# Attention maxima over 128 rows, and a written table of places for jobs and output groups

## The chip, the cores and the metric

One Trainium2 chip; the program runs on 8 cores, each with its own 256 of the 2,048 tokens as queries. A core has five engines that run side by side and wait for each other by semaphores: TensorE (matmuls, from a queue of weight loads and matmuls), VectorE, ScalarE, GpSimd and SyncE (here the issuer of all DMAs). The metric is the device time of the slowest core in microseconds.

## The reference

A transformer block on `x` (2048 x 256): self-attention, cross-attention on `ctx` (1601 x 192), and a GEGLU feed-forward, each on a layer norm and added to `x`.

```python
def _attn(xq, xc, Wq, Wk, Wv, Wo, bo):          # 16 heads of 64
    q, k, v = (xq @ Wq), (xc @ Wk), (xc @ Wv)   # each split into heads
    scores = jnp.einsum('bnhd,bshd->bhns', q, k) * scale
    attn = jax.nn.softmax(scores, axis=-1)
    out = jnp.einsum('bhns,bshd->bnhd', attn, v).reshape(B, N, HEADS * D_HEAD)
    return out @ Wo + bo
...
x = _attn(_ln(x, g1, b1), _ln(x, g1, b1), Wq1, Wk1, Wv1, Wo1, bo1) + x
x = _attn(_ln(x, g2, b2), context, Wq2, Wk2, Wv2, Wo2, bo2) + x
x = _geglu_ff(_ln(x, g3, b3), Wp, bp, Wf, bf) + x
```

All in fp32. `_geglu_ff` is `a * gelu(gate) @ Wf + bf`, with `a, gate` the halves of `x @ Wp + bp`.

## The kernel before

**Units.** A unit is a pair of heads: units 0 to 7 belong to the first attention (layer 0), 8 to 15 to the second (layer 1). A unit has one step for each tile of 128 keys, 16 in layer 0 and 13 in layer 1. `STEPS` (from `schedule` and `unit_jobs`) is one list that every engine walks through: a step may have a tile, a list of jobs, and a `copy_out`. Before unit 0 stands a start of single jobs without tiles (norm, transposition, the first projections and maxima), and between unit 7 and unit 8 another such stage.

**A tile.** TensorE makes its scores (`scores`, L528 and L534): for each head a matmul of the keys' high and low parts against the queries' high part, and one of the high part and a row of ones against the queries' low part and the negative row maximum. ScalarE takes the exponential (`exp`, L738) into one of four `probs` buffers (`RING`), GpSimd adds it to `sums` (L501), and TensorE multiplies it by the values (`weighted_values`, L548), one head in each half of the columns. An exponential waits until the tile four before it has been used by `weighted_values` and added by GpSimd. In this kernel `weighted_values` runs at a step's end for all tiles that are behind, when two of them are, and at a `copy_out` (the first step of the next unit); the tile of the step itself joins the list after that. I call such a run an output group.

**Jobs.** Beside its own tiles, unit u prepares unit T = u + 1: `q` and `k` 0 to 3 (projections; four key chunks of 512 or some 400 keys), eight `max` jobs (chunk `n // 2`, query tile `n % 2`), `row` (the row maxima, turned and sent by DMA into the queries' low part), `v` (values of a later quarter of the heads), and `sum` and `y` of unit u - 1 (denominator and output projection), `ctx` (transposes of the context) and splits of weights (`wk`, `wv`, `ff`) that are VectorE's alone. The work jobs share two PSUM banks inside the units and take them in turn; a job waits until its bank's last user has been read (`taken`). A max job is two matmuls, one for each head, into two of three banks; VectorE reduces each (L864), and TensorE waits for `max_taken` before it writes a bank again.

**Keys.** After a `k` job ScalarE copies each head's 64 rows, rounded, into `k_both` (L775, then `hi_ready`), VectorE writes the low part into the other 64 rows (L927, then `taken`), and SyncE copies the high part into `k_one`. `q_hi` holds the queries' high part twice, in both halves of the rows. The maxima use the 64 rows of the high part alone (L565 to L567).

**VectorE's order.** It doesn't follow the list quite: in each step it first takes the maxima, then the key splits that were left over from earlier steps (`late`), then the step's other jobs; the step's own key splits are left over to the next one.

**The end.** In unit 15 VectorE splits the feed-forward weights in twelve pieces (`ff`, L849 and L851), one in each step from 0 to 11, beside `sum` and `y` of unit 14 (steps 1 and 4). Then come sum, output, norm and the feed-forward (L712 and L693).

Of the kernel before, what the change touches and what calls it, by code (L numbers as in the profile page):

```python
# [11 lines left out]
P = 128  # L12
# [87 lines left out]

def unit_jobs(u):

    layer, T = layer_of(u), u + 1
    S = LAYERS[layer].steps
    slots = [[] for _ in range(S)]
    ahead = T < UNITS
    within = ahead and layer_of(T) == layer
    Q = {0: 1, 1: 1, 2: 2, 3: 2, 4: 3, 5: 3, 10: 6, 11: 6, 12: 7, 13: 7}.get(u)
    if within:
        for n, t in enumerate(range(3, 11) if layer == 0 else range(2, 10)):  # L110
            slots[t].append(max_job(T, n))
        slots[0].append(("q", T))
        slots[12 if layer == 0 else 10 if Q is not None else 11].append(("row", T))
    if ahead:
        for j, t in enumerate((1, 3, 5, 7) if layer == 0 else (0, 2, 3, 5)):
            slots[t].append(("k", T, j))
    if u > 0 and u != PAIRS:
        slots[12 if layer == 0 else 1 if T == UNITS else 10].append(("sum", u - 1))
        slots[14 if layer == 0 else 4 if T == UNITS else 12].append(("y", u - 1))
    if Q is not None:  # L120
        jobs = [("v", Q, n) for n in range(LAYERS[layer].value_jobs)]
        half = len(jobs) - len(jobs) // 2
        for job, t in zip(jobs[half:] if u % 2 else jobs[:half], (9, 11, 13, 15) if layer == 0 else (7, 8, 9, 11)):
            slots[t].append(job)
    if 1 <= u <= 4:
        slots[14].append(("ctx", 2 * u - 2))
        slots[15].append(("ctx", 2 * u - 1))
    wv = {2: 2, 4: 3, 6: 4, 7: 5, 10: 6, 12: 7}.get(u)
    if wv is not None:
        slots[0] += [("wv", wv), ("load_wv", wv + 1)]  # L130
    if u + 2 < UNITS:
        slots[10].append(("wk", u + 2))
    if u + 3 < UNITS:
        slots[1].append(("load_qk", u + 3))
    if u > 0 and T < UNITS:
        slots[S - 1].append(("load_wo", T))
    if u == UNITS - 2:
        slots[2].append(("load_ff",))
    if T == UNITS:
        for k in range(FF_PIECES):  # L140
            slots[k].append(("ff", k))
    return slots
# [99 lines left out]
def xattn_block(nc, x, ctx, cols, bias, wqk, wv, wo, wp, wf, out):  # L242
# [5 lines left out]
    with stack:  # L248
# [256 lines left out]
        def _(pe):  # L505
# [48 lines left out]
            def max_pair(job):  # L554
# [111 lines left out]
            for step in STEPS:  # L666
# [8 lines left out]

                if len(behind) == 2 or step.copy_out is not None:
# [44 lines left out]
        def _(act):  # L721
# [82 lines left out]
            for step in STEPS:  # L804
                if step.tile is not None:
                    exp(*step.tile)
                for job in step.jobs:
                    job_part(job)
# [12 lines left out]
        def _(dve):  # L821
# [153 lines left out]
            late = []  # L975
            for step in STEPS:
                maxima = [job for job in step.jobs if job[0] == "max"]
                for job in maxima:
                    job_part(job)
                if maxima or step.tile is not None:  # L980
                    for job in late:
                        job_part(job)
                    late = []
                for job in step.jobs:
                    if job[0] == "k":
                        late.append(job)
                    elif job[0] != "max":
                        job_part(job)
# [67 lines left out]
```

## Time and profile before

| | |
|---|---|
| runs | 607.07, 609.89, 672.46 us; median 609.89 |
| the profiled execution | 608.31 us; span of its slowest core 606.2 us (cores 602.2 to 606.2) |
| busy on that core | TensorE 560.2 us (92%), VectorE 384.1, ScalarE 291.5, GpSimd 290.3 |
| mean granted clock of TensorE | 0.971 of 2.4 GHz |

The span is from the first to the last instruction of the program on a core; the 2.1 us beside it lie around that. An engine's busy time is the union of its instructions' durations. For TensorE that says less than for the others, since its matmuls overlap and their ends are modelled: what a matmul costs is read from the starts. A line of the views in order of time has the start, the length of the merged stretch, the engine, the line of the kernel, the operation, the tensors (out <- in), the shape (rows x columns of the array, then the moving operand) and the count; in brackets the idle time before it and what ended it.

### The profile page before, as it was taken

The page shows a single profiled execution, that of the slowest core. Times are in us where ns is not written, and L with a number is a line of the kernel's source. Part 1 is how long each engine was busy: PE and PEld are TensorE (multiplying, and loading weights), DVE is VectorE, ACT ScalarE, POOL GpSimd, SP SyncE. Part 2 cuts the span into 40 slices and gives each one's busy share as a digit, 9 for nine tenths or more (in the row PEclk, how much of TensorE's full clock was granted, in tenths as well). Part 3 has the DMA queues.
Part 4 walks back from the last instruction along what each step waited for, and adds up shares of the span by engine and source line. Part 5 has one row for each costly group of instructions (what it writes and reads, how often), then busy time and mean ns, then how long its engine had stood idle before and what let it go on. Part 6 is the DMA issues. An engine that isn't in the chain of part 4 may idle for free.

```text
span 606.2 us, 9636 instructions; the slowest of 8 cores (602.2 to 606.2 us)
## 1 busy us (share of the span) xinstructions
PE 560.2 (92%) x3550; PEld 410.9 (68%) x3550; DVE 384.1 (63%) x671; ACT 291.5 (48%) x558; POOL 290.3 (48%) x228
## 2 busy tenths in 40 slices
PE   1689999999999999999999889999999999999468
PEld 1558676777767777676677676667776777666357
DVE  5875836658375673838644437587575847588944
ACT  1525546464554645545463444646464555544231
POOL 5420665545455554556681006575554636477300
PEclk9999999999999999999999869999999999999859
DMA  8421202022021311203100203213030302080000
GB/s 226 127 49 53 72 18 69 21 62 52 10 70 28 69 36 35 64 10 87 44 15 2 68 0 73 54 36 90 11 73 9 73 10 56 23 248 11 1 1 18
DMA packets 21052, 31.40 MB, mean 52 GB/s; under 512 B 3085, under 2 KB 13454, under 8 KB 20750
## 3 DMA queue, kind: packets, MB, share of 16 engines
q1 hardware_dynamic: 21006, 30.79, 19.6%
q8 instruction: 29, 0.48, 0.3%
q14 instruction: 17, 0.14, 0.1%
HBM read 15.53 MB, written 0.26 MB: 26 GB/s over the span
## 4 chain that ended last, share of the span: by engine, by line
PE 84%; DVE 8%; ACT 4%; DMA 2%; issue 2%; SPq 0%; DVEq 0%
PE attn_out L548 18%; PE work L603 13%; PE work L616 12%; PE scores L528 12%; PE max_scores L566 9%; PE scores L534 8%; PE work L653 2%; DMA v_sb<-x 2%; PE scores L616 2%; PE work L627 2%; PE max_scores L712 2%; PE work L645 1%; DVE part_max L864 1%; DVE xn_hi L849 1%; DVE xn_lo L851 1%
## 5 line engine op out<-in xcount | busy, mean ns | idle before, releaser
L501 POOL TENSOR_TENSOR sums<-sums,probs 128x512 f32<-128x512 f32 (+1 forms) x194 | 250.4, 1291 | 138.1 <-ACT probs L738 132.3
L738 ACT ACTIVATE probs<-scores 128x512 f32<-128x512 f32 (+1 forms) x232 | 136.5, 598 | 126.6 <-PE scores L534 121.7
L864 DVE TENSOR_REDUCE part_max<-max_scores 128x1 f32<-128x512 f32 (+2 forms) x256 | 149.2, 627 | 59.6 <-PE max_scores L566 57.6
L528 PE MATMUL scores<-q_hi,k_both 128*128 128x256 f32 (+1 forms) x464 | 134.6, 313 | 0.0
L548 PE MATMUL attn_out<-probs,v_sb 128*64 128x256 f32 (+1 forms) x928 | 126.2, 391 | 0.4 <-ACT probs L738 0.3
L534 PE MATMUL scores<-q_lo,k_one 65*128 65x256 f32 (+1 forms) x464 | 120.7, 283 | 0.7 <-DMA q_lo<-max_rows 0.7
L528 PEld LDWEIGHTS scores<-q_hi,k_both 128*128 128x128 f32 (+1 forms) x464 | 87.2, 188 | 48.1 <-issue 29.5
L775 ACT CAST k_both<-work 64x512 fp32r<-64x512 f32 (+2 forms) x122 | 64.9, 532 | 52.3 <-PE work L603 51.4
L534 PEld LDWEIGHTS scores<-q_lo,k_one 65*128 65x128 f32 (+1 forms) x464 | 87.4, 188 | 2.0 <-issue 0.9
L927 DVE TENSOR_TENSOR k_both<-work,k_both 64x512 fp32r<-64x512 f32 (+2 forms) x122 | 76.6, 628 | 19.0 <-ACT k_both L775 16.6
L548 PEld LDWEIGHTS attn_out<-probs,v_sb 128*64 128x64 f32 (+1 forms) x928 | 56.9, 136 | 42.8 <-issue 15.6
L501 POOL TENSOR_TENSOR sums<-probs 128x512 f32<-128x512 f32 x16 | 21.0, 1312 | 117.8 <-ACT probs L738 117.8
L566 PE MATMUL max_scores<-k_both,q_hi 64*128 64x512 f32 (+2 forms) x256 | 65.7, 481 | 6.1 <-ACT k_both L775 3.3
L787 ACT COPY v_sb<-work 128x512 f32<-128x512 f32 (+1 forms) x51 | 29.1, 573 | 55.9 <-PE work L616 55.8
L927 DVE TENSOR_TENSOR q_lo<-work,q_hi 64x256 fp32r<-64x256 f32 x30 | 12.6, 421 | 58.0 <-ACT q_hi L780 57.8
L566 PEld LDWEIGHTS max_scores<-k_both,q_hi 64*128 64x128 f32 x256 | 26.7, 189 | 27.8 <-ACT k_both L775 5.7
L616 PE MATMUL work<-w_v_parts,xn_hi 128*128 128x256 f32 x232 | 42.7, 286 | 0.0
L603 PE MATMUL work<-xn_hi,w_k 128*128 128x512 f32 x116 | 38.6, 414 | 0.0
L932 DVE RECIPROCAL sum_recip<-work 128x256 f32<-128x256 f32 x14 | 24.6, 1758 | 19.0 <-PE work L645 19.0
L616 PEld LDWEIGHTS work<-w_v_parts,xn_hi 128*128 128x128 f32 x232 | 33.6, 189 | 2.2 <-issue 2.2
L603 PE MATMUL work<-ctx_hi,w_k 128*128 128x400 f32 (+1 forms) x64 | 25.6, 400 | 0.0
L603 PEld LDWEIGHTS work<-xn_hi,w_k 128*128 128x128 f32 x116 | 19.7, 189 | 7.9 <-issue 5.3
(136 smaller groups left out, 654.7 us busy)
## 6 DMA issues: line engine op xcount, KB each, us to landing
k_one<-k_both SPq DMA_DIRECT2D x64, 128.0 KB, 2.3
k_one<-k_both SPq DMA_DIRECT2D x48, 100.0 KB, 2.2
w_qk<-wqk SPq DMA_DIRECT2D x16, 256.0 KB, 3.6
v_sb<-x SPq DMA_DIRECT2D x4, 512.0 KB, 9.5
w_v<-wv SPq DMA_DIRECT2D x8, 256.0 KB, 3.9
w_o<-wo SPq DMA_DIRECT2D x16, 128.0 KB, 2.1
v_sb<-wp SPq DMA_DIRECT2D x1, 2048.0 KB, 10.2
k_one<-k_both SPq DMA_DIRECT2D x16, 100.5 KB, 2.3
```

The lines of the kernel that those rows point to most:

```text
L501: nc.gpsimd.tensor_tensor(acc, probs[0:rows, (g - 1) % RING, :] if t == 1 else acc, probs[0:rows, g % RING, :], ALU.add).then_inc(sums_add ...
L528: nc.tensor.matmul(dst, k_both[b][a][:, cut], q_hi[b][a][:, :], start=True, stop=False)
L534: last = nc.tensor.matmul(dst, k_one[b][a][:, cut], q_lo[b][:, a, :], start=False, stop=True)
L548: last = nc.tensor.matmul(out_bank[a * HALF:(a + 1) * HALF, 0:QUERIES], v_sb[0:m, Q % 2, t, col:col + HALF], probs[0:m, g % RING, a * QUER ...
L566: nc.tensor.matmul(max_banks[n % 3][:, 0:width], q_hi[T % 2][a][rows, i * P:(i + 1) * P], k_both[T % 2][a][rows, start:start + width], sta ...
L603: last = nc.tensor.matmul(work[:, 0:width], w_k[0:rows, part, :], src[0:rows, start:start + width], start=(n == 0), stop=(n == len(terms) ...
L616: last = nc.tensor.matmul(work[0:m, (t % 2) * QUARTER:(t % 2 + 1) * QUARTER], src[0:rows, t * P:t * P + m], w_v_parts[Q % 2][0:rows, part, :],
L738: nc.scalar.activation(probs[0:m, g % RING, :], score_banks[g % 2][0:m, :], ACT.Exp, scale=SCALE).then_inc(probs_ready, 1)
L775: last = nc.scalar.copy(k_both[T % 2][a][rows, start:start + width], work[rows, 0:width])
L787: nc.scalar.copy(v_sb[0:m, Q % 2, 2 * n:2 * n + tiles, :], work[0:m, 0:tiles * QUARTER].rearrange("p (t n) -> p t n", n=QUARTER)).then_inc ...
L864: nc.vector.tensor_reduce(part_max[:, a * Q_TILES + i, j:j + 1], max_banks[n % 3][:, 0:width], AX.X, ALU.max).then_inc(max_taken, 1)
L927: last = nc.vector.tensor_tensor(lo, work_of(job)[rows, 0:width], hi.bitcast(FP32), ALU.subtract)
```

## The change

Three edits. The maxima take all 128 rows of `k_both` and `q_hi`, so that the low part of the keys is in them; for that they wait for `taken` of the key chunk, in place of `hi_ready`. The steps of each unit's jobs come from a table, `PLACES`, in which `pv` also says where an output group runs (the rule of two tiles goes, the one at a `copy_out` stays). And VectorE walks through the jobs in the order of the list, without `late`. The start and the stage between the layers keep their lists. The table may name `exp` as a place for the exponential; no line of it does, so exponentials stay first in a step.

```diff
+PLACES = {}
+for _u in (0,):
+    PLACES[_u] = ("k0 q", "pv", "m0 k1 qk pv", "m1", "v0 m2 k2 k3 pv", "m3 v1", "m4 v2", "m5 pv",
+        "m6", "", "m7", "pv", "pv wk", "row", "pv", "v3")
+for _u in (1, 2, 3, 4, 5, 6,):
+    PLACES[_u] = ("wv q k0", "k1", "m0 k2 pv", "m1 k3 v0 qk", "m2", "pv m3 pv", "", "m4", "pv m5",
+        "v1 m6", "v2", "m7", "sum wk pv row", "ctx0", "pv ctx1", "wo v3 y")
+for _u in (7,):
+    PLACES[_u] = ("", "k0", "k1", "pv k2", "", "k3 pv", "", "pv", "wk qk pv", "pv", "sum", "",
+        "pv wv", "", "wo y", "")
+for _u in (8, 9,):
+    PLACES[_u] = ("k0 q", "k1 m0", "k2 pv", "m1 k3", "", "m2 pv", "m3 pv m4 qk", "m5", "m6 m7",
+        "wk", "sum pv row", "pv", "y wo")
+for _u in (10, 11, 12, 13,):
+    PLACES[_u] = ("k0 wv q", "m0", "k1", "qk m1 k2", "pv m2", "m3 v0", "m4 k3 v1 m5 pv", "m6 sum",
+        "m7", "wk v2 pv", "row pv", "wo", "v3 y")
+for _u in (15,):
+    PLACES[_u] = ("ff0 ff1 ff2 ff3 sum", "ff4", "pv", "ff5", "", "y", "", "ff6 pv", "ff7", "pv",
+        "ff8", "", "ff9 ff10 ff11 pv")
...
                 if i == 0:
-                    pe.wait_ge(hi_ready, COUNTS.split["k", T, j] + 1)
+                    pe.wait_ge(taken(("k", T, j)), uses["k", T, j])
                 for a in range(2):
...
-                    rows = slice(a * HALF, (a + 1) * HALF)
-                    nc.tensor.matmul(max_banks[n % 3][:, 0:width], q_hi[T % 2][a][rows, i * P:(i + 1) * P],
-                                     k_both[T % 2][a][rows, start:start + width],
+                    nc.tensor.matmul(max_banks[n % 3][:, 0:width], q_hi[T % 2][a][:, i * P:(i + 1) * P],
+                                     k_both[T % 2][a][:, start:start + width],
                                      start=True, stop=True).then_inc(max_ready, 1)
...
+                    elif job[0] == "pv":
+                        for tile in behind:
+                            weighted_values(*tile)
+                        behind = []
-                if len(behind) == 2 or step.copy_out is not None:
+                if step.copy_out is not None:
                     for tile in behind:
                         weighted_values(*tile)
                     behind = []
...
-            late = []
             for step in STEPS:
-                maxima = [job for job in step.jobs if job[0] == "max"]
-                for job in maxima:
+                for job in step.jobs:
                     job_part(job)
-                if maxima or step.tile is not None:
-                    for job in late:
-                        job_part(job)
-                    late = []
-                for job in step.jobs:
-                    if job[0] == "k":
-                        late.append(job)
-                    elif job[0] != "max":
-                        job_part(job)
```

(The tuples of the table, one string for each step, are set in fewer lines here. Unit 14 has the lines of units 8 and 9, with `lff`, the loads of the feed-forward, at the end of step 2.) A word of the table that has no job in a unit gives none: `ctx` is there in units 1 to 4, `wv` in units 2, 4, 6, 7, 10 and 12, `v` where a quarter's values are due, `m`, `q` and `row` where the next unit is of the same layer. Before, `unit_jobs` placed the eight maxima in steps 3 to 10 (layer 1: 2 to 9), one in each, the key chunks in steps 1, 3, 5 and 7 (layer 1: 0, 2, 3 and 5), `sum` in step 12 (10) and `y` in step 14 (12).

## Rows read from the trace of the kernel before

**Rows 1.** Page, parts 1 and 4: busy time, and the chain that ended last.

```profile
PE 560.2 (92%) x3550; PEld 410.9 (68%) x3550; DVE 384.1 (63%) x671; ACT 291.5 (48%) x558; POOL 290.3 (48%) x228
...
PE 84%; DVE 8%; ACT 4%; DMA 2%; issue 2%; SPq 0%; DVEq 0%
```

**Rows 2.** Waits of TensorE (line waited for: us in total, times, longest us).

```profile
PE work L653 <- issue: 2.5, 7, 0.6
PE max_scores L566 <- DVE part_max L864: 2.2, 5, 0.9
```

**Rows 3.** TensorE in order of time, unit 4 (start us, us, instruction, count).

```profile
206.75 0.28 PE L528 MATMUL scores<-q_hi,k_both 128*128 128x256 f32 x1
206.87 0.28 PE L534 MATMUL scores<-q_lo,k_one 65*128 65x256 f32 x1
207.08 0.50 PE L566 MATMUL max_scores<-k_both,q_hi 64*128 64x512 f32 x2
207.51 1.08 PE L548 MATMUL attn_out<-probs,v_sb 128*64 128x256 f32 x8
208.52 0.39 PE L528 MATMUL scores<-q_hi,k_both 128*128 128x256 f32 x1
208.75 0.28 PE L534 MATMUL scores<-q_lo,k_one 65*128 65x256 f32 x1
...
209.20 0.49 PE L566 MATMUL max_scores<-k_both,q_hi 64*128 64x512 f32 x2
209.62 0.73 PE L603 MATMUL work<-xn_hi,w_k 128*128 128x512 f32 x2
210.19 0.63 PE L603 MATMUL work<-xn_lo,w_k 128*128 128x512 f32 x2
210.66 0.62 PE L603 MATMUL work<-xn_hi,w_k 128*128 128x512 f32 x2
```

**Rows 4.** TensorE in order of time, end of unit 15.

```profile
565.21 1.47 PE L645 MATMUL scores<-probs,ones 128*64 128x256 f32 x12
566.51 0.60 PE L645 MATMUL scores<-sums,ones 128*64 128x256 f32 x4
```

**Rows 5.** TensorE in order of time, unit 10.

```profile
415.40 0.45 PE L566 MATMUL max_scores<-k_both,q_hi 64*128 64x400 f32 x2
415.78 0.45 PE L603 MATMUL work<-ctx_hi,w_k 128*128 128x400 f32 x1
416.07 0.35 PE L603 MATMUL work<-ctx_lo,w_k 128*128 128x400 f32 x1
416.25 0.34 PE L603 MATMUL work<-ctx_hi,w_k 128*128 128x400 f32 x1
```

**Rows 6.** VectorE's groups by shape: the maxima of layer 1 (busy us, mean ns; idle).

```profile
L864 DVE TENSOR_REDUCE part_max<-max_scores 128x1 f32<-128x400 f32 x96 | 50.3, 569 | 14.4 <-PE max_scores L566 13.5
```

**Rows 7.** The start in order of time: TensorE, ScalarE, VectorE.

```profile
34.41 1.05 PE L603 MATMUL scores<-xn_hi,w_k 128*128 128x512 f32 x2
36.72 0.50 PE L566 MATMUL max_scores<-k_both,q_hi 64*128 64x512 f32 x2 [1.26 <-ACT k_both L775]
...
42.13 0.50 PE L566 MATMUL max_scores<-k_both,q_hi 64*128 64x512 f32 x2 [1.26 <-ACT k_both L775]
...
35.50 1.17 ACT L775 CAST k_both<-scores 64x512 fp32r<-64x512 f32 x2 [4.37 <-PE scores L603]
...
38.58 1.39 DVE L927 TENSOR_TENSOR k_both<-scores,k_both 64x512 fp32r<-64x512 f32 x2
```

**Rows 8.** Stretches around the stage between the layers (stretch, length, busy by engine, PEclk).

```profile
338.00:341.40 3.40, 2.63 (x17) 2.00 (x16) 0.94 (x3) 2.35 (x6) 0.00 (x0) 1.00 0.36 112
342.90:360.00 17.10, 15.39 (x55) 12.13 (x55) 6.55 (x14) 3.86 (x7) 0.00 (x0) 0.50 0.08 20
```

**Rows 9.** VectorE in order of time, unit 15.

```profile
550.99 1.76 DVE L932 RECIPROCAL sum_recip<-work 128x256 f32<-128x256 f32 x1 [1.10 <-PE work L645]
...
572.87 1.75 DVE L932 RECIPROCAL sum_recip<-scores 128x256 f32<-128x256 f32 x1
```

More of the change, by code:

```diff
@@ L98, in max_job @@
     return ("max", T, n // Q_TILES, n % Q_TILES)
+VALUE_WORK = {0: 1, 1: 1, 2: 2, 3: 2, 4: 3, 5: 3, 10: 6, 11: 6, 12: 7, 13: 7}
+PLACES = {}
+for _u in (0,):
+    PLACES[_u] = (
+        "k0 q",
+        "pv",
+        "m0 k1 qk pv",
+        "m1",
+        "v0 m2 k2 k3 pv",
+        "m3 v1",
+        "m4 v2",
+        "m5 pv",
+        "m6",
+        "",
+        "m7",
+        "pv",
+        "pv wk",
+        "row",
+        "pv",
+        "v3",
+    )
+for _u in (1, 2, 3, 4, 5, 6,):
+    PLACES[_u] = (
+        "wv q k0",
+        "k1",
+        "m0 k2 pv",
+        "m1 k3 v0 qk",
+        "m2",
+        "pv m3 pv",
+        "",
+        "m4",
+        "pv m5",
+        "v1 m6",
+        "v2",
+        "m7",
+        "sum wk pv row",
+        "ctx0",
+        "pv ctx1",
+        "wo v3 y",
+    )
+for _u in (7,):
+    PLACES[_u] = (
+        "",
+        "k0",
+        "k1",
+        "pv k2",
+        "",
+        "k3 pv",
+        "",
+        "pv",
+        "wk qk pv",
+        "pv",
+        "sum",
+        "",
+        "pv wv",
+        "",
+        "wo y",
+        "",
+    )
+for _u in (8, 9,):
+    PLACES[_u] = (
+        "k0 q",
+        "k1 m0",
+        "k2 pv",
+        "m1 k3",
+        "",
+        "m2 pv",
+        "m3 pv m4 qk",
+        "m5",
+        "m6 m7",
+        "wk",
+        "sum pv row",
+        "pv",
+        "y wo",
+    )
+for _u in (10, 11, 12, 13,):
+    PLACES[_u] = (
+        "k0 wv q",
+        "m0",
+        "k1",
+        "qk m1 k2",
+        "pv m2",
+        "m3 v0",
+        "m4 k3 v1 m5 pv",
+        "m6 sum",
+        "m7",
+        "wk v2 pv",
+        "row pv",
+        "wo",
+        "v3 y",
+    )
+for _u in (14,):
+    PLACES[_u] = (
+        "k0 q",
+        "k1 m0",
+        "k2 pv lff",
+        "m1 k3",
+        "",
+        "m2 pv",
+        "m3 pv m4 qk",
+        "m5",
+        "m6 m7",
+        "wk",
+        "sum pv row",
+        "pv",
+        "y wo",
+    )
+for _u in (15,):
+    PLACES[_u] = (
+        "ff0 ff1 ff2 ff3 sum",
+        "ff4",
+        "pv",
+        "ff5",
+        "",
+        "y",
+        "",
+        "ff6 pv",
+        "ff7",
+        "pv",
+        "ff8",
+        "",
+        "ff9 ff10 ff11 pv",
+    )
 def unit_jobs(u):
@@ L104, in unit_jobs @@
     S = LAYERS[layer].steps
-    slots = [[] for _ in range(S)]
     ahead = T < UNITS
     within = ahead and layer_of(T) == layer
[L108 to L116, printed above, removed]
@@ L145, in schedule @@
+    return [[job for word in line.split() for job in jobs_of(word)] for line in PLACES[u]]
 def schedule():
@@ L804, in _ @@
             for step in STEPS:
-                if step.tile is not None:
+                if step.tile is not None and ("exp",) not in step.jobs:
                     exp(*step.tile)
                 for job in step.jobs:
-                    job_part(job)
+                    if job[0] == "exp":
+                        exp(*step.tile)
+                    else:
+                        job_part(job)
                 if step.copy_out is not None:
```

62 lines of the change are left out of this document (37 added, 25 removed).

## The prediction

> **What bounds the kernel now.** I read the page first, then TensorE's waits, then TensorE's instructions in order of time, then VectorE's. The page says that TensorE is busy for 92% of the span and carries 84% of the chain that ended last [rows 1]. The waits say that little inside the units makes it wait: 2.5 us before outputs and 2.2 us before maxima that VectorE holds up, over the whole run [rows 2]. So a unit lasts as long as its stream of matmuls takes to issue, and the price of an instruction is the distance from its start to the next start, not its duration (0.28 us, while the next one starts after 0.12).
>
> The reader is to see three kinds of use of the array in [rows 3]. Full matmuls (128 rows, 128 columns) of 256 wide follow each other at 0.12 us, those of 512 at 0.235 (two take 0.47 from 210.19 on). A pair of maxima (64 rows each) stands as one line of two, since both start together; it starts 0.21 after the last full matmul instead of 0.12 (+0.09), the next instruction follows 0.43 or 0.42 later, and where that one is full, its second comes late as well (the two from 209.62 on take 0.57 instead of 0.47: +0.10). An output group (`weighted_values`, 128x64, two column halves side by side) takes 1.01 for eight instructions, and the full matmul behind it is followed after 0.23 instead of 0.12. Without a change of kind, twelve instructions of this shape take 1.30, so 0.217 for two and 0.43 for a tile [rows 4]. A group of two tiles thus costs 0.87 of streaming, 0.09 to enter, 0.14 more inside and at its end, and 0.11 behind it: every change between kinds costs about 0.34 in and out.
>
> The Trainium skill, page TensorEngine Tiling (Array Packing), section Tiling Modes, says that changing the tiling mode drains the TensorE; the rows above agree, at 0.34 us for a column group.
>
> **Part 1, the pairs.** After the change both maxima are full matmuls and stay in the stream. In layer 0 (512 wide) a pair between full matmuls now costs 0.09 + 0.42 + 0.10 = 0.61 and will cost 2 x 0.235 = 0.47: -0.14. A pair followed by an output group costs 0.09 + 0.43 = 0.52 and will cost 0.47 + 0.09, as the group must then enter from the full kind: +0.04. From `unit_jobs` of before, in units 0 to 6 four pairs of eight are of each sort: 28 x 0.14 - 28 x 0.04 = 2.8 us. In layer 1 (400 wide) the pair's next start follows after 0.38, the second full matmul after 0.29 instead of 0.18 [rows 5]: 0.09 + 0.38 + 0.11 = 0.58 becomes 2 x 0.18 = 0.36, so -0.22; before a group 0.47 becomes 0.45. Units 8 to 14 have 39 pairs of the first sort and 17 of the second: 8.6 + 0.3 = 8.9. I round the sum down to 11 us. The eight pairs of the stage between the layers are paced by VectorE's maxima (1.14 a pair, twice the row of [rows 6]) and gain nothing.
>
> **Part 2, the output groups.** Before, a group runs whenever two tiles are behind, and at each unit's end; counted over the steps, runs of the column kind number 124. The table has 98 (a second `pv` in the same step finds nothing left and issues nothing). Two of the 26 lie in unit 15, where VectorE decides, and four were transposes of ctx whose neighbours hide most of the change. 20 x 0.34 = 6.8 us. The work inside the groups is the same. Low bound 10 x 0.34, if a group of four tiles runs into the ring of four `probs`; high bound 24 x 0.34.
>
> **Part 3, the wait for both halves.** `max_pair` now waits until VectorE has made the low halves (`taken`), not until ScalarE has made the high ones (`hi_ready`). In the units the table puts at least one step between a key chunk and its first pair, and score, output and value matmuls cover it. Without that cover it costs one VectorE pass over both heads, 1.39 us [rows 7]. At the start the list of steps is unchanged, and there the cover is missing: chunks 1 and 2 are followed at once by their first pair. Today the chunk's matmuls end, ScalarE casts for 1.17 us, and the pair starts at once, with TensorE idle for 1.26, at both chunks [rows 7]. With the change VectorE's 1.39 comes between. Chunk 3 has a value job between, which ends just as ScalarE does, so 1.39 is bare there too. Three times 1.39 is 4.2; pairs that no longer change the array give back some 0.7: +3.5 us. The rest of the start is one stream of matmuls, so this shifts the end.
>
> **Part 4, the clock behind that wait.** A chunk's turn lasts 42.13 - 36.72 = 5.4 us now [rows 7] and 6.8 with the wait, in which TensorE would be idle for 1.26 + 1.39 = 2.65. In the stage between the layers it was busy for only 2.63 of 3.40 us (modelled ends, so less in truth), and the granted clock then stood at 0.50 for 17.1 us [rows 8]; at the start of before, with half the idle time, it rose to full and stayed. I therefore expect the low level (1.2 GHz) for one such stretch. At half rate the turn's work of 4.1 us becomes 8.3 in a turn of 10.9, so 0.76 of such a stretch is matmuls that take double: 17.1 x 0.76 / 2 = 6.5 us. Bounds 0 and 6.5; nearer the upper, as the gaps are longer than in that stage: +5.
>
> **Part 5, VectorE in order.** The late key splits lose their deferral. A split then holds up the maxima behind it until ScalarE's cast is there, and `max_taken` holds TensorE, since three banks serve two maxima a pair. VectorE has room, as it is busy for 63% of the span [rows 1]. It has none in units 8, 9 and 14, where the table puts four pairs in steps 6 to 8: VectorE needs 4 x 1.14 = 4.6 us, TensorE's three steps 3 x 0.48 + 4 x 0.36 + one group of 0.77 = 3.7; with the backlog of the k3 split I take 1.3 a unit, 3.9. Against it stand waits of before that go, since outputs now stand further behind their sums: 2.5 + part of 2.2 [rows 2]. Net +1; low bound -4 (those of before all go), high bound +9 (one head's split, 0.69, at half of the 28 chunks of layer 0).
>
> **Part 6, the tail.** In unit 15 VectorE splits the feed-forward weights. Before, it stands idle for 1.10 us waiting for the sum, and takes the last reciprocal at 572.87, when TensorE has long been done (566.51 + 0.60) [rows 4, 9]. Four pieces now stand ahead of the sum and fill that gap: -1. The output of unit 14 waits for them, so TensorE stands for 1 to 3 us at step 5; if the clock falls there, its last 11 us of work take up to double: bounds -2 and +6. SP's loads keep their waits, and each still lands long before its use.
>
> **The sum.** The profiled execution took 608.3 us (span 606.2, 2.1 around it), inside the runs shown (607.07 lowest, 609.89 median). 608.3 - 11 - 6.8 + 3.5 + 5 + 1 - 1 = 599.0 us.
>
> **Rivals.** (a) *The clock stays up at the start.* Then the 5 us go: 594. For it: idle stretches of 1.26 did no harm before. Against: the stage between the layers. (b) *VectorE's order becomes the bound* and the kernel is slower: if the first pair of each of 28 layer-0 chunks waited for one head's split, 0.69, that adds 19 us: 618. It is slower than before from 0.33 us a chunk on (9.3 / 28). Against it speaks the step or more between chunk and pair. (c) *Long output groups stop ScalarE.* With four tiles in a group, the next exponential can only start when the group's first tile is used. There are 16 groups of four tiles or more; if each cost one exponential, 0.60, that is 10 us: 609, no change. Against it: scores run two tiles ahead of it, and three more tiles (1.3 us) follow in the group. (d) *The two 64-row maxima really share the array*, so that full rows double them: 128 pairs at 2 x 0.235 instead of 0.235 + 0.1 would add some 17 us to what before costs without part 1, 608.3 + 17 - 6.8 + 8.5 = 627. Both do start together, but the next instruction comes after 0.42, not 0.235, so little is shared. The page TensorEngine Tiling (Array Packing) of the Trainium skill, section Overview, promises up to twice the speed for a contraction of 64 or less, which speaks against this change; the 0.42 does not bear it out.
>
> **Chances.** Forecast 0.50 (its own range 594 to 604), (a) 0.27, (b) 0.08, (c) 0.09, (d) 0.03, none of these 0.03. About 2% is what a measurement of this kernel can tell from no change, so faster means under 596 and slower over 620. Faster: most of (a), 0.22, and a third of the forecast, 0.18: 0.40. Slower: (d), half of (b) and some of the rest: 0.09. Same: 0.51. The range reaches from (a) with the low bounds of parts 2 and 5 in part, 589, to (c), 609.
>
> **What would show it.** Maxima as 128-row matmuls 0.24 or 0.18 apart, with no late start behind them; 98 column groups; between 36 and 52 us waits of maxima for VectorE's k_both of about 2.65; a granted clock of 0.5 in part of 37 to 60; units of layer 0 some 1.1 us shorter and those of layer 1 some 1.5. The prediction is wrong if units don't get shorter (b, c or d), or if the start doesn't get longer.

## The result and the profile after

The changed kernel takes 584.71 us (median; 582.98 to 585.63) beside 608.48 us of the kernel before in the same session: ratio 0.962, 95% interval 0.957 to 0.967. Ratios here and below are of fast runs alone; slower ones, in which one die shows a lower granted clock, are left out. It is faster by 3.8%, where I had forecast 1.5% and a range whose low end was 589. The profiled execution took 585.63 us, its slowest core spans 583.5 (cores 579.6 to 583.5).

The page after, parts 1 and 4, answers to [rows 1]; then TensorE's waits, which answer to [rows 2]:

```profile
PE 535.9 (92%) x3550; PEld 424.8 (73%) x3550; DVE 383.6 (66%) x671; ACT 294.2 (50%) x558; POOL 291.0 (50%) x228
...
PE 84%; DVE 8%; ACT 3%; DMA 2%; issue 2%; SPq 0%; DVEq 0%; ACTq 0%
```

```profile
PE max_scores L697 <- DVE k_both L1064: 7.2, 4, 2.7
...
PE work L784 <- issue: 2.1, 1, 2.1
...
PE max_scores L697 <- DVE part_max L1001: 1.3, 3, 0.7
```

TensorE still bounds the kernel, with 24 us less to do. The waits for VectorE's maxima went from 2.2 to 1.3 and those before outputs from 2.5 to 2.1, of which all 2.1 is the one in unit 15. A new line, 7.2 us for `k_both`, stands almost wholly at the start.

Where the time went is read best by marks: the first score matmul of units 0, 7, 8 and 15 on each core. All later tables have these five stretches, in us, as the median of the eight cores; the start differs by up to 5 us between cores of one run, and its median by 3 us between kernels that share it (after 60.4; e3, e4 and e5, told of below, 57.4 to 58.0). The units differ by 0.2 us at most between cores of after, and of before but for 193.3 on core 6, where the clock fell.

| kernel | start | units 0 to 6 | unit 7 and stage | units 8 to 14 | unit 15 and end | span |
|---|---|---|---|---|---|---|
| before | 53.9 | 243.9 | 57.9 | 190.4 | 57.8 | 604.3 |
| after | 60.4 | 233.6 | 52.2 | 178.0 | 58.0 | 581.8 |
| slowest core, before | 56.1 | 243.9 | 57.9 | 190.4 | 57.9 | 606.2 |
| slowest core, after | 60.8 | 233.6 | 53.0 | 178.0 | 58.2 | 583.5 |

Unit 4 in TensorE's order of time, after; it answers to [rows 3]:

```profile
204.19 0.28 PE L666 MATMUL scores<-q_lo,k_one 65*128 65x256 f32 x1
204.31 0.63 PE L697 MATMUL max_scores<-k_both,q_hi 128*128 128x512 f32 x2
204.78 0.63 PE L734 MATMUL work<-xn_hi,w_k 128*128 128x512 f32 x2
...
205.71 0.63 PE L734 MATMUL work<-xn_hi,w_k 128*128 128x512 f32 x2
206.27 1.08 PE L680 MATMUL attn_out<-probs,v_sb 128*64 128x256 f32 x8
207.28 0.39 PE L660 MATMUL scores<-q_hi,k_both 128*128 128x256 f32 x1
207.50 0.28 PE L666 MATMUL scores<-q_lo,k_one 65*128 65x256 f32 x1
```

The pair enters 0.12 after the score (no 0.09 more), takes 0.47 to the next start, and the two behind it take 0.46 (205.24 less 204.78; before 0.57). The output group still pays: 0.56 for the two instructions ahead of it instead of 0.47, 1.01 inside, 0.22 behind it.

The start, TensorE, ScalarE and VectorE in order of time, after; it answers to [rows 7]:

```profile
34.16 0.63 PE L734 MATMUL scores<-xn_hi,w_k 128*128 128x512 f32 x2
37.48 1.18 PE L697 MATMUL max_scores<-k_both,q_hi 128*128 128x512 f32 x2 [2.69 <-DVE k_both L1064]
...
45.72 0.73 PE L697 MATMUL max_scores<-k_both,q_hi 128*128 128x512 f32 x2 [2.69 <-DVE k_both L1064]
...
52.43 0.73 PE L697 MATMUL max_scores<-k_both,q_hi 128*128 128x512 f32 x2 [1.26 <-DVE k_both L1064]
...
34.83 1.17 ACT L909 CAST k_both<-scores 64x512 fp32r<-64x512 f32 x2 [3.94 <-PE scores L734]
...
36.03 1.39 DVE L1064 TENSOR_TENSOR k_both<-scores,k_both 64x512 fp32r<-64x512 f32 x2 [1.75 <-ACT k_both L909]
```

ScalarE's cast (to 36.00), then VectorE's 1.39, then the pair: TensorE is idle for 2.69 + 2.69 + 1.26 = 6.6 us instead of 1.26 + 1.26.

Stretches with their granted clock (column PEclk), after; the last two answer to [rows 8]:

```profile
37.60:41.00 3.40, 3.40 (x14) 3.21 (x15) 1.29 (x2) 0.00 (x0) 0.00 (x0) 0.50 0.21 48
...
338.00:344.80 6.80, 4.83 (x27) 3.36 (x26) 5.18 (x11) 1.44 (x3) 0.00 (x0) 1.00 0.01 2
344.80:348.20 3.40, 3.40 (x19) 3.40 (x18) 0.00 (x0) 1.20 (x3) 0.00 (x0) 0.50 0.00 1
```

Behind the first wait of 2.69 the clock stands at 1.2 GHz for 3.4 us here; from that wait on it does so on seven of the eight cores, once or twice, for 3.4 to 10.2 us in all, and not at all on core 6. In the stage it stands there for 3.4 us on this core, on three others too, and not at all on four; before, 17.1 us on six cores.

VectorE in unit 15, after; it answers to [rows 9]:

```profile
532.10 1.75 DVE L1069 RECIPROCAL sum_recip<-work 128x256 f32<-128x256 f32 x1
...
550.08 1.75 DVE L1069 RECIPROCAL sum_recip<-scores 128x256 f32<-128x256 f32 x1
```

The idle 1.10 before the first reciprocal is gone.

### The profile page after: what moved, and what is told of

Its sections match the earlier page's. It is cut to its first block, busy times and chain, and to the rows that moved or that the text cites. A ratio compares the mean times of both kernels' runs of the same rounds, so it can differ in the third digit from the quotient of the medians.

```text
span 583.5 us, 9636 instructions; the slowest of 8 cores (579.6 to 583.5 us)
## 1 busy us (share of the span) xinstructions
PE 535.9 (92%) x3550; PEld 424.8 (73%) x3550; DVE 383.6 (66%) x671; ACT 294.2 (50%) x558; POOL 291.0 (50%) x228
## 4 chain that ended last, share of the span: by engine, by line
PE 84%; DVE 8%; ACT 3%; DMA 2%; issue 2%; SPq 0%; DVEq 0%; ACTq 0%
PE attn_out L680 17%; PE work L734 12%; PE work L747 11%; PE max_scores L697 11%; PE scores L660 10%; PE scores L666 9%; DMA v_sb<-x 2%; PE work L784 2%; PE scores L747 2%; PE max_scores L846 2%; PE work L758 2%; DVE k_both L1064 1%; ACT k_both L909 1%; PE work L776 1%; DVE xn_lo L988 1%
## 5 line engine op out<-in xcount | busy, mean ns | idle before, releaser
L660 PE MATMUL scores<-q_hi,k_both 128*128 128x256 f32 (+1 forms) x464 | 132.1, 308 | 0.4 <-ACT probs L872 0.4
L680 PE MATMUL attn_out<-probs,v_sb 128*64 128x256 f32 (+1 forms) x928 | 121.0, 390 | 0.0
L697 PE MATMUL max_scores<-k_both,q_hi 128*128 128x512 f32 (+2 forms) x256 | 81.5, 396 | 10.3 <-DVE k_both L1064 7.2
L680 PEld LDWEIGHTS attn_out<-probs,v_sb 128*64 128x64 f32 (+1 forms) x928 | 59.6, 137 | 39.9 <-issue 11.7
L697 PEld LDWEIGHTS max_scores<-k_both,q_hi 128*128 128x128 f32 x256 | 41.4, 192 | 25.3 <-DVE part_max L1001 8.2
L921 ACT COPY v_sb<-work 128x512 f32<-128x512 f32 (+1 forms) x51 | 29.2, 575 | 42.9 <-PE work L747 42.8
L734 PE MATMUL work<-xn_hi,w_k 128*128 128x512 f32 x116 | 37.4, 405 | 0.0
L1078 DVE TENSOR_TENSOR x_own<-x_own,work 128x512 f32<-128x512 f32 x14 | 9.6, 686 | 25.7 <-PE work L784 25.7
L734 PEld LDWEIGHTS work<-xn_hi,w_k 128*128 128x128 f32 x116 | 21.4, 189 | 4.3
## 6 DMA issues: line engine op xcount, KB each, us to landing
v_sb<-wp SPq DMA_DIRECT2D x1, 2048.0 KB, 10.5
```

The lines of the kernel that those rows point to most:

```text
L660: nc.tensor.matmul(dst, k_both[b][a][:, cut], q_hi[b][a][:, :], start=True, stop=False)
L680: last = nc.tensor.matmul(out_bank[a * HALF:(a + 1) * HALF, 0:QUERIES], v_sb[0:m, Q % 2, t, col:col + HALF], probs[0:m, g % RING, a * QUER ...
L734: last = nc.tensor.matmul(work[:, 0:width], w_k[0:rows, part, :], src[0:rows, start:start + width], start=(n == 0), stop=(n == len(terms) ...
L921: nc.scalar.copy(v_sb[0:m, Q % 2, 2 * n:2 * n + tiles, :], work[0:m, 0:tiles * QUARTER].rearrange("p (t n) -> p t n", n=QUARTER)).then_inc ...
```

## The experiments

The theory behind the prediction has three parts that can be taken apart: what full rows save, what the wait for both halves costs, and what the places and VectorE's order do for that wait. The edits named "rows" and "wait" are the two in `max_pair`; "list order" is VectorE without `late`; "late order" is the one before, with a left-over split taken ahead of a maximum of its own chunk, since with the wait that would else stand for ever, and with list order in steps without a tile. With the old places no maximum stands in a unit ahead of its chunk's split, so in e6 and e10 VectorE's order in the units is that of before.

| kernel | start | units 0 to 6 | unit 7 and stage | units 8 to 14 | unit 15 and end | ratio to before |
|---|---|---|---|---|---|---|
| e10: 64 rows, wait, old places, late order | 60.2 | 275.6 | 55.5 | 212.7 | 57.4 | 1.098 |
| e6: full rows, wait, old places, late order | 58.1 | 271.4 | 53.2 | 207.2 | 57.8 | 1.075 |
| e1: full rows, wait, old places, list order | 58.6 | 265.5 | 52.5 | 202.0 | 57.7 | 1.054 |
| e5: after, late order | 58.0 | 249.7 | 51.8 | 204.1 | 57.6 | 1.029 |
| e3: after, old rule for output groups | 57.4 | 244.6 | 53.1 | 191.3 | 56.4 | 1.002 |
| e11: after, 64 rows, wait | 61.8 | 240.0 | 54.2 | 187.6 | 56.9 | 1.004 |
| e2: after, 64 rows, no wait | 53.7 | 240.0 | 55.6 | 187.5 | 57.1 | 0.989 |
| e9: before, full rows and wait in the stage | 54.8 | 243.9 | 52.9 | 190.3 | 57.4 | 0.994 |
| e4: after, 64 rows in the stage | 57.8 | 233.6 | 54.5 | 178.0 | 58.0 | 0.962 |
| e7: after, another order of the start | 57.5 | 233.6 | 51.8 | 178.0 | 57.9 | 0.960 |
| e8: e7, and the sum earlier in unit 15 | 57.1 | 233.6 | 51.8 | 178.0 | 58.7 | 0.960 |
| e12: after, 64 rows and no wait at the start | 54.1 | 233.6 | 52.9 | 178.0 | 58.1 | 0.957 |

**e1: the rows and VectorE's order without the table.** The kernel before with full rows, the wait, and list order; places and output groups as before.

```diff
-                    pe.wait_ge(hi_ready, COUNTS.split["k", T, j] + 1)
+                    pe.wait_ge(taken(("k", T, j)), uses["k", T, j])
...
-                    rows = slice(a * HALF, (a + 1) * HALF)
...
-            late = []
...
+                for job in step.jobs:
                     job_part(job)
```

> The kernel before with two of the three edits: maxima over 128 rows that wait for both halves, and VectorE in the order of the list; the places of jobs and output groups are those of before. Theory 1 (a change of kind in the array costs what the rows of before show, and full-row maxima keep the granted clock up between the layers): start 61 us, units 0 to 6 together 241 (before 243.9), unit 7 with the stage behind it 53 (before 57.9), units 8 to 14 together 182 (before 190.5), rest 58; span 594. Theory 2 (the gain comes from the table, which puts jobs further behind what they wait for; full rows bring little, and the stage's clock is a matter of where its idle times fall): units as before, the stage 58, span 610.

640.27 us, ratio 1.054 (1.051 to 1.057): slower by 33 us in the units, which neither theory had. Two rows of TensorE's waits, and pairs in units 1 and 10 of e1 in order of time:

```profile
PE max_scores L565 <- issue: 14.8, 14, 2.4
...
PE max_scores L565 <- DVE part_max L863: 7.2, 31, 0.7
```

```profile
109.37 0.28 PE L534 MATMUL scores<-q_lo,k_one 65*128 65x256 f32 x1
109.67 0.50 PE L565 MATMUL max_scores<-k_both,q_hi 128*128 128x512 f32 x1
110.39 0.50 PE L565 MATMUL max_scores<-k_both,q_hi 128*128 128x512 f32 x1 [0.22 <-DVE part_max L863]
...
436.52 0.61 PE L565 MATMUL max_scores<-k_both,q_hi 128*128 128x400 f32 x2 [1.20 <-issue]
```

In unit 1 the second of the pair starts 0.72 after the first instead of 0.235: a key split stands ahead of the reduction that would free its bank. The larger row, 14.8 us, is one wait in each of 14 units, before its first pair. The profile names no releaser for it, but in unit 10 VectorE's split of that chunk ends at 436.43, and the pair starts at 436.52: it is the wait for both halves. TensorE's idle stretches in the units of this core add up to 24.2 us, against 4.3 before. So VectorE's work on the keys becomes a bound here, as in rival (b), and the gain hangs on the places. The other 13 of the 33 us I did not settle; the clock, which falls for 3.4 us at a time in units 0, 8, 12 and 14, has a share in them.

**e6: the same with the late order.**

```diff
...
-                for job in step.jobs:
+                for job in maxima + late:
                     job_part(job)
+                late = [job for job in step.jobs if job[0] == "k"]
...
```

> The kernel before with the first edit alone in the units: maxima over 128 rows that wait for both halves, the old places and groups, VectorE's old order inside the units; only in the steps without a tile does VectorE follow the list. The run with rows and the list's order took 266 and 203 us in units 0 to 6 and 8 to 14, where the kernel before took 244 and 190. If VectorE's order made that loss: 241 and 182 (244 and 190 less the pairs' 2.8 and 8.9), the stage with unit 7 at 53, span 594. If the wait for both halves made it, with places too close behind the key chunks: 260 and 198 or more, span 625 or above.

653.47 us, ratio 1.075 (1.071 to 1.078). TensorE and VectorE in unit 3 of e6:

```profile
149.89 0.28 PE L534 MATMUL scores<-q_lo,k_one 65*128 65x256 f32 x1
151.05 0.73 PE L565 MATMUL max_scores<-k_both,q_hi 128*128 128x512 f32 x2 [0.87 <-DVE k_both L926]
...
148.29 1.29 DVE L863 TENSOR_REDUCE part_max<-max_scores 128x1 f32<-128x512 f32 x2 [0.99 <-PE max_scores L565]
149.60 1.39 DVE L926 TENSOR_TENSOR k_both<-work,k_both 64x512 fp32r<-64x512 f32 x2
```

The split waits behind the maxima and ends at 150.99; the pair that needs it starts at 151.05, 1.16 after the last score. A deferral that cost little while maxima used the high half alone now holds up the first pair of every chunk in layer 0, and of two chunks in four in layer 1: here list order is the better one by 11 us.

**e10: the wait alone.** e6 with the 64 rows of before, so in the units it differs from before in this alone:

```diff
-                    pe.wait_ge(hi_ready, COUNTS.split["k", T, j] + 1)
+                    pe.wait_ge(taken(("k", T, j)), uses["k", T, j])
```

> The kernel before with its 64-row maxima, but each pair waits for both halves of its keys; units in their old places, VectorE's late splits in the units as before. It differs from e6 only in the rows. Theory (the wait for the low halves, with the old places, makes e6's loss, and not the full rows): units 0 to 6 take 270 us or more, units 8 to 14 207 us or more, span 650 to 660, since the pairs of 64 rows cost a few us more than e6's and the stage's low clock comes back. Rival (the full rows themselves cost it): the units stay near before, 244 and 190 us, and the span near 610.

666.99 us, ratio 1.098 (1.092 to 1.103). Its row in TensorE's waits:

```profile
PE max_scores L566 <- DVE k_both L927: 34.7, 31, 2.7
```

Without full rows the loss in the units is 54 us, with them (e6) 44. So the wait makes the loss, and the rows give some 10 of it back; a part of both is the clock, which falls in more units of e10 and e6 than of before.

**e2 and e11: the table with 64 rows.** e2 is the kernel after with `hi_ready` and 64 rows as before; e11 has the 64 rows alone and keeps the wait.

```diff
-                    pe.wait_ge(taken(("k", T, j)), uses["k", T, j])
+                    pe.wait_ge(hi_ready, COUNTS.split["k", T, j] + 1)
...
+                    rows = slice(a * HALF, (a + 1) * HALF)
...
```

> The changed kernel with the first edit undone: maxima over 64 rows that wait for the high half alone; the table and VectorE's order stay. Theory 1: every pair again leaves and enters the stream, so units 0 to 6 take 241, units 8 to 14 187, the stage's clock falls to half for some 17 us and unit 7 with the stage takes 58, the start is back at 56; span 601. Theory 2: units 234 and 178 as in the changed kernel, the stage 53, and the start 56; span 579.

> The kernel after with 64-row maxima, but with the wait for both halves kept; it differs from e2 only in that wait and from after only in the rows. Theory (the table's places and VectorE's order cover the wait): in the units as e2, 239 to 241 us for units 0 to 6 and 184 to 186 for units 8 to 14; only the start is longer than e2's 57.2, about 61 us; span 600 to 603, ratio 0.985 to 0.995. Rival (the wait costs in the units too, and full rows give more than e2 shows): units 0 to 6 242 us or more, units 8 to 14 188 or more, span over 606.

e2: 601.68 us, ratio 0.989 (0.986 to 0.993). e11: 611.09, ratio 1.004 (1.000 to 1.007), so its time is the rival's. Its units are not: on cores whose clock stays up, e2 and e11 have the same to 0.1 us (240.0 and 184.4), so with the table and list order the wait costs nothing there, as the theory said. Against full rows that is 6.4 + 6.4 us for the changes of kind. Two other things make the time. The start is 61.8 against e2's 53.7 in the median, as the wait stands bare there; that is all of the 7.1 us between the median spans of the two (600.6 and 593.5). And the cores of e11 differ by as much again (its spans and mean granted clocks):

```profile
core 2: 606.2 us, clock 0.952
...
core 6: 595.3 us, clock 0.980
```

With 64 rows the granted clock falls to 0.5 in units 8, 9 or 14 on some cores of both kernels, for 3.4 to 6.8 us at a time (core 2 of e11 loses 1.5 in unit 8, 3.1 in unit 9 and 1.6 in unit 14 against core 6). In units 0 to 6 and 9 to 14 it does so on no core of after, nor of before; in unit 8 of these two it is low in the first half alone. In the median of e2's units 8 to 14 the clock makes 3.1 us (187.5 against 184.4), beside the 6.4 of the rows.

**e3: the old rule for output groups in the table.**

```diff
-                    elif job[0] == "pv":
-                        for tile in behind:
-                            weighted_values(*tile)
-                        behind = []
-                if step.copy_out is not None:
+                if len(behind) == 2 or step.copy_out is not None:
```

> The changed kernel with output groups by the old rule (two tiles behind, at the step's end) in place of the table's pv; jobs, rows and order stay. Theory 1: some 20 to 24 more changes of kind at 0.34 us, 7 to 8 us: span 591. Rival (long groups hold up the exponentials by as much as they save): span within 2 us of 583.5.

609.06 us, ratio 1.002 (1.000 to 1.003): the whole gain is gone, far more than either expectation had. Runs of the column kind (matmuls of 64 columns) in units 0 to 6 and 8 to 14, counted from the trace: before 107, after 84, e3 115. By the price of the prediction the 31 more than after are 31 x 0.34 = 10.5 of the 24.3 us; a part of the others are waits that a group had covered. TensorE's waits in e3, and its order of time in unit 3:

```profile
PE max_scores L697 <- ACT q_hi L910: 3.8, 6, 1.5
...
PE work L762 <- DVE query_max L1001: 3.4, 8, 0.5
```

```profile
160.42 0.65 PE L776 MATMUL work<-sums,ones 128*64 128x256 f32 x4
161.46 0.27 PE L762 MATMUL work<-ident,query_max 128*4 128x128 f32 x1 [0.39 <-DVE query_max L1001]
161.66 1.08 PE L680 MATMUL attn_out<-probs,v_sb 128*64 128x256 f32 x8
```

`row` needs the last maximum from VectorE; the table puts the output group ahead of it, the old rule puts it behind. These two rows hold 7.2 us, of which the first had 1.1 after too; how the remaining 8 are spread over smaller gaps I did not settle.

**e5: the late order in the table.** The kernel after with VectorE's order of e6.

```diff
...
-                for job in step.jobs:
+                for job in maxima + late:
                     job_part(job)
+                late = [job for job in step.jobs if job[0] == "k"]
...
```

> The changed kernel with VectorE's old order inside the units (maxima first, key splits left over to the next step, unless a maximum of the step needs one); in the steps without a tile the order stays that of the list. Theory 1 (with the table's places the order of VectorE is hidden): units 0 to 6 within 2 us of 233.6, units 8 to 14 within 2 us of 178.0, span 582 to 587. Rival (the order of the list is what lets the splits be there in time for the full-row maxima): units 10 us longer or more, span 594 or above.

625.42 us, ratio 1.029 (1.025 to 1.032): 42 us more in the units. A wait in TensorE's order of time in e5, with VectorE beside it:

```profile
114.00 0.63 PE L734 MATMUL work<-xn_hi,w_k 128*128 128x512 f32 x2
115.79 0.51 PE L747 MATMUL work<-w_v_parts,xn_hi 128*128 128x256 f32 x2 [1.16 <-DVE k_both L1064]
...
114.34 1.39 DVE L1064 TENSOR_TENSOR k_both<-work,k_both 64x512 fp32r<-64x512 f32 x2
```

The value job takes the bank that the split before has yet to read (`taken`): a split that is late stops not only its maxima but the next job on its bank.

**e9 and e4: the stage between the layers.** e9 is the kernel before with full rows and the wait for unit 8's pairs alone, which run in the stage; e4 is the kernel after with 64 rows there alone.

```diff
...
+                    rows = slice(0, P) if T == PAIRS else slice(a * HALF, (a + 1) * HALF)
...
```

> The kernel before, with one thing of the change in one place: the eight pairs of unit 8, which run in the stage between the layers, contract over all 128 rows and wait for both halves of their keys; everything else, order and places too, is as before. Theory (the stage's 4.9 us came from full-row maxima, which keep the granted clock up): unit 7 with the stage takes about 53 us instead of 57.9, the granted clock in the stage is low for 0 to 3.4 us instead of 17.1, span about 601 to 602, ratio about 0.99. Rival (the stage's gain came from the table's places around it, or from VectorE's order there): 57 to 58 us, the clock low for about 17 us as before, ratio 1.00.

> The changed kernel with 64-row maxima in the stage between the layers alone (the eight pairs of unit 8); the waits stay. Theory 1 (full rows keep the clock up there): the granted clock falls to 0.5 for some 14 to 17 us from about 335 on, unit 7 with the stage takes 57 to 58, span 588. Rival (the clock held because the stage's idle times lie elsewhere now): clock and the 53 us as in the changed kernel, span 583.5.

e9: 604.33 us, ratio 0.994 (0.992 to 0.996), unit 7 with the stage 52.9 instead of 57.9. A stretch of e9 on its slowest core, where before had 17.1 us at 0.50 [rows 8]; then the stretch of e4 on its slowest core:

```profile
344.30:347.70 3.40, 3.40 (x15) 2.78 (x13) 1.94 (x5) 0.59 (x1) 0.00 (x0) 0.50 0.36 80
```

```profile
335.70:349.40 13.70, 11.99 (x46) 9.30 (x46) 5.79 (x13) 2.02 (x4) 0.00 (x0) 0.50 0.00 1
```

So full rows in this one place are enough for a gain of 5.0 us; four cores of e9 show no low clock there at all. The wait has no part in it: in e9 the last keys of unit 8 are split at 315.67, and the stage's first pair starts at 341.39. The same ten value matmuls of the stage, in e9 and in the kernel before:

```profile
348.59 0.28 PE L619 MATMUL work<-w_v_parts,ctx_hi 128*128 128x256 f32 x1
...
349.75 0.71 PE L569 MATMUL max_scores<-k_both,q_hi 128*128 128x402 f32 x3
```

```profile
348.90 0.58 PE L616 MATMUL work<-w_v_parts,ctx_hi 128*128 128x256 f32 x1
...
351.33 1.03 PE L566 MATMUL max_scores<-k_both,q_hi 64*128 64x402 f32 x3
```

1.16 us against 2.43. e4 (586.33 us, ratio 0.962, 0.959 to 0.966) shows the limit of the reading: with 64 rows in the changed kernel the stage is 2.3 us longer (54.5; 3.4 to 13.7 us low), not 5, and its ratio can't be told from that of after. Of the 5.7 us by which unit 7 and stage are shorter after (medians), 1.2 lie in unit 7 itself, up to its last score (21.4 instead of 22.6), and 2.3 are the full rows by e4. The other 2.2 stay open: with 64 rows the clock is low there for 17.1 us on most cores of before, but for 3.4 to 13.7 in e4, e2 and e10, of which e10 has the places of before.

**e7, e8 and e12: the start and the end.** e7 puts another job between each chunk of the start and its pairs; e8 also moves `sum` ahead of two pieces in unit 15; e12 is the kernel after with 64 rows and `hi_ready` for the maxima of the start alone.

```diff
-             *parts("split", 3), ("k", 0, 1), max_job(0, 2), ("v", 0, 0), max_job(0, 3), ("k", 0, 2), max_job(0, 4),
+             *parts("split", 3), ("k", 0, 1), ("v", 0, 0), ("k", 0, 2), max_job(0, 2), max_job(0, 3), ("v", 0, 1),
...
-        "ff0 ff1 ff2 ff3 sum",
+        "ff0 ff1 sum ff2 ff3",
...
+                    rows = slice(a * HALF, (a + 1) * HALF) if T == 0 else slice(0, P)
```

> The changed kernel with the start's list in another order: each key chunk is followed by a value job and by the next key chunk before its first pair of maxima. If the start's 4.7 us over the kernel before come from the bare wait for VectorE's split (2.86, 2.86 and 1.41 us of TensorE's time against 1.56, 1.33 and 0): the three waits go, the first scores come at 54 to 57 instead of 60.8, the granted clock stays up from about 40 us on, span 578 to 580. Rival (the start is then bound by VectorE's and ScalarE's own work on keys and maxima): first scores at 59 or later, span 582 or above.

> The same, and in unit 15 the sum of unit 14 stands behind two feed-forward pieces instead of four. If VectorE sets the end (its work there has no gap in the changed kernel): TensorE's wait of 2.2 us before the output of unit 14 goes, but the last reciprocal doesn't come earlier: span within 1 us of the run with the start's new order. If TensorE's wait, and the half clock behind it, set the end: 2 us shorter or more.

> The kernel after, but the eight pairs of the start (the maxima of unit 0) keep 64 rows and wait for ScalarE's high half only, as before; all other maxima are as after. Theory (at the start the wait for the low halves and the clock's short drops behind it are a plain loss of some 5 to 6 us, and nothing of the later gain hangs on it): first scores of unit 0 at 53 to 54 us in the median core instead of 60.4, units unchanged at 233.6 and 178.0, spans 574 to 578, time about 578, ratio 0.948 to 0.953: faster than before and after. Rival (the start is bound elsewhere, or the units lose what the start wins): ratio 0.957 or more, start above 57.

e7: 583.67 us, ratio 0.960 (0.956 to 0.963), start 57.5, no less than the 57.4 to 58.0 of e3, e4 and e5, which share the start of after. Most of the wait only moved, as e7's TensorE and VectorE show:

```profile
40.46 0.74 PE L697 MATMUL max_scores<-k_both,q_hi 128*128 128x512 f32 x1 [2.58 <-DVE part_max L1001]
...
38.29 1.39 DVE L1064 TENSOR_TENSOR k_both<-work,k_both 64x512 fp32r<-64x512 f32 x2 [1.43 <-ACT k_both L909]
39.72 2.48 DVE L1001 TENSOR_REDUCE part_max<-max_scores 128x1 f32<-128x512 f32 x4
```

VectorE, in list order, waits for the next chunk's cast before it reduces, and the third maximum waits for its bank. e8: 583.98, ratio 0.960 (0.956 to 0.963). Unit 15's scores on its slowest core take 15.6 us instead of 19.4, what follows 42.8 instead of 38.8: VectorE sets the end in both orders. e12: 581.99, ratio 0.957 (0.954 to 0.960), its start back at 54.1, with two waits of 1.26 like this one as before:

```profile
39.67 0.50 PE L701 MATMUL max_scores<-k_both,q_hi 64*128 64x512 f32 x2 [1.26 <-ACT k_both L913]
```

The start and, but for one core, the spans (574.8 to 579.1) came as the theory said; the time lies 4 us above the 578 and the ratio above its range. e12 has the lowest time here: its slowest core spans 579.1 us against 583.5 of the change. But the ratio intervals of the two overlap, so that it is faster than the change is not shown.

## Why the prediction was wrong

By the marks of the slowest cores, forecast and measured change in us:

| stretch | parts | forecast | measured |
|---|---|---|---|
| start | 3, 4 | +8.5 | +4.7 |
| units 0 to 6, 8 to 14 | 1, 2, 5 | -16.8 | -22.7 |
| unit 7 and stage | part 1, last sentence | 0 | -4.9 |
| unit 15 and end | 6 | -1 | +0.3 |
| sum | | -9.3 | -22.6 |

**Part 1, the pairs: mechanism right, sizes off both ways.** Each price came as read (0.47 a pair, nothing behind it). With the table's places the rows are worth 6.4 us in layer 0 instead of 2.8, and 6.4 in layer 1 instead of 8.9 (e2 on cores with full clock against after). That the sum, 12.8, is near the 11 is partly luck: the two misses cancel. I had counted the pairs ahead of a group in the old places, four in eight; in e2's trace 55 of the 56 in layer 0 have a full matmul behind them, the sort that saves (0.15 each, but for those that stand directly behind a group). In layer 1 only some of them save the 0.22 that I took for all; others save 0.12 to 0.17 (e2 against after). Rival (d) falls: full rows cost 0.47, not more than the pair of 64 rows.

The Trainium skill, page TensorEngine Tiling (Array Packing), section Overview, promises up to twice the speed for a contraction of 64 or less. These runs don't show it for pairs of 64 rows inside a stream of full ones: there full rows are faster by 12.8 us over 112 pairs, 0.11 a pair.

**Part 2, the output groups: right, three more.** 107 runs became 84: 23 x 0.34 = 7.8 instead of 6.8, still by my price. Rival (c) falls: in units 0 to 6 and 8 to 14 of after TensorE is idle for 2.3 us in all, none of it for ScalarE's exponentials.

**The step that failed in the units is Part 5.** I let VectorE's order add 1 us net. Table and order together gave 434.3 - 424.4 = 9.9 us (before against e2 at full clock), of which groups explain 7.8; so waits fell by 2 instead of rising by 1, inside my bounds. TensorE's idle stretches in these units agree: 4.3 us before, 2.7 in e2, 2.3 after. Of the 5.9 us that the units' sum misses by, 3 are this step, 1.8 Part 1 and 1.0 Part 2. The shortage I had worked out for units 8, 9 and 14 did not show: they are 1 to 2 us shorter. The mechanism of rival (b) is real, but only in other places: e1, e6 and e10 lose 33 to 54 us in the units, mostly to it, and e5 42. What I missed is that places, groups and order cover the wait together: take away the table (e1), its groups alone (e3) or the order alone (e5), and 24 to 56 us come back.

**The stage between the layers is the step I missed.** I wrote that its pairs are paced by VectorE and gain nothing, with 17.1 us at half clock in front of me [rows 8]. At that clock TensorE's own matmuls set much of the pace (2.43 against 1.16 us). Full rows in this stage alone give 5.0 us, with the clock low for 0 to 6.8 us there (e9). In the kernel after, 1.2 of the 4.9 are unit 7's own, and of the other 3.7 no more than 2.3 are shown to be the full rows' (e4).

**Part 3, the wait at the start: right.** 6.6 - 2.5 = 4.1 us more idle time, 4.2 forecast; e12, which takes it out, has the start of before.

**Part 4, the clock behind that wait: it fell, but too long a fall was forecast.** 3.4 to 6.8 us at a time instead of 17.1. The start grew by 4.7 us on the slowest core and 6.5 in the median, and in the medians of e3, e4 and e5, which share it, by 3.5 to 4.1; so 0 to 3 us are left for the clock, after 3.5 of Part 3, instead of 5. I had carried over the length of a stretch from a stage whose maxima had 64 rows; with full rows that very stage fell for 3.4 us or not at all.

**Part 6, the tail: right on VectorE, with a term left out.** From the first piece to the start of the last reciprocal VectorE takes 23.7 us instead of 24.8, and TensorE waits 2.1 in unit 15, within the 1 to 3; the clock falls there for 3.4 us. But the first piece starts 1.0 us behind the unit's first score instead of 0.3 ahead of it. `y` of unit 13 stands in the last step of unit 14 in both kernels, and VectorE waits for it and adds its result first; before, an output group of 1.0 us stood between its matmuls and unit 15's scores, after none does. So this term is mostly the mark that moved.

The sum misses by 13.3 us: 5.9 in the units, 4.9 in the stage, 3.8 at the start, less 1.3 at the end. The range ended too high because I gave a low bound to parts 2 and 5 only, none to the stage, and took the clock's fall at the start as likelier than rival (a), which at 594 still lay 9 above the result.

## What to carry to other kernels

A wait that is made longer (here from the high half of a chunk to both) has to be priced in the order that stands after the whole change, since the same wait cost nothing with one set of places and over 40 us with another; an edit that loses alone can be what another one needs. Where a stage already runs at the low clock, ask first what the edit does to that clock, ahead of which engine paces it. And an edit that pays in the units can be left out where it doesn't: with 64 rows at the start alone (e12) the start is back at 54.1.

## What was not expected of the hardware

The shape of a few matmuls bears on the granted clock: in the same stage, with nothing else changed but eight pairs and what they wait for, 64 rows leave TensorE at 1.2 GHz for 17.1 us on most cores and 128 rows for 3.4 to 6.8 us or not at all (e9). In the five kernels with 64 rows there (before, e2, e4, e10, e11) the clock falls in the stage on every core, for 3.4 to 17.1 us; in the nine with full rows for 6.8 at most, and on no core of e7. Full rows alone don't keep it up: e1, e5 and e6 have them too, and there, where TensorE waits more, it falls for 3.4 to 6.8 us at a time in units 0 and 8 to 14. And in unit 15, where VectorE sets the end, its passes of one shape take two times, mostly by whether GpSimd is adding up exponentials (after, VectorE's and GpSimd's order of time):

```profile
529.01 0.42 DVE L986 CAST xn_hi<-v_sb 128x512 fp32r<-128x512 f32 x1
529.46 0.69 DVE L988 TENSOR_TENSOR xn_lo<-v_sb,xn_hi 128x512 fp32r<-128x512 f32 x1
...
541.62 1.50 DVE L986 CAST xn_hi<-v_sb 128x512 fp32r<-128x512 f32 x1
543.15 1.66 DVE L988 TENSOR_TENSOR xn_lo<-v_sb,xn_hi 128x512 fp32r<-128x512 f32 x1
...
539.84 6.12 POOL L633 TENSOR_TENSOR sums<-sums,probs 128x512 f32<-128x512 f32 x4 [2.37 <-ACT probs L872]
```

GpSimd works from 530.13 to 537.47 and from 539.84 to 545.96. Seven of the 24 passes, five wholly beside it and two for the most part, take 1.0 to 1.1 us more each, some 7 us together. No run here tried to part the two, so the cause is argued and not shown.
